# One transformer layer on one core: the FFN of two tiles made at once as split products

## The chip, the cores and the metric

The kernel runs on one core of one Trainium2 chip. The metric is the device time of one execution in microseconds, the median of several runs. TensorE (PE) multiplies matrices, VectorE (DVE), ScalarE (ACT) and GpSimd (POOL) work on rows, SyncE (SP) issues most transfers. Each engine works through its own queue in order, and the engines wait for each other by semaphores.

## What is computed

```python
# x: (2, 1024, 256), ctx: (2, 77, 192), 8 heads of 128
n = layernorm(x)
q, k, v = n @ Wq, ctx @ Wk, ctx @ Wv
attn = softmax(q_h @ k_h.T * scale)
x = x + (concat_h(attn @ v_h) @ Wo + bo)      # called x1 below
n = layernorm(x)
shared = square(relu(n @ Ws1)) @ Ws2          # 256 -> 128 -> 256
routed = 8 experts, weighted with trunc(softmax(top-2 of n @ Wr))
return x + shared + routed
```

The routed weights are truncated, so a routed part is only left where one of them reaches 1. Both kernels test at the end whether that can happen; with these inputs it does not, and that branch is not run.

## The kernel before

The 2 x 1024 rows are 16 tiles of 128, alternately of the first and the second batch row, so the parity of a tile (`par`) also names its buffers. Ahead of the tiles the weights are folded: scores of all 8 heads of a tile come from one product with `a_hi`, `a_lo` (8 x 77 = 616 columns, two halves of 308), and attention with the output weights from one product with `u_hi`, `u_lo`. Most products are made as three f32r products of a high part, which is the value rounded to f32r, and a low part, which is the rest: high x high, low x high, high x low (`three`). Making the two parts of something that TensorE has left in PSUM takes a copy on ScalarE (the high part) and then a subtraction on VectorE (the low part).

The steady loop is a pipeline over tiles. Step t does, engine by engine:

- TensorE: turns the normalised probabilities of tile t in five blocks of 128 columns (`transposes`, into `g_ps`), scores of tile t+2 (`scores`, 12 products of 308 columns, into `s_ps`), between them turns x1 of tile t-1 (`transposes_x1`, two blocks, into `o_ps`), then the FFN (`ffn`): row products of tile t-2 and hidden units of tile t-1, these as plain f32 products of 128 columns; then attention of tile t (15 products of 256 columns, into `o_ps`).
- ScalarE: copy of all five turned blocks (`pt_hi`, 640 columns), copy of the turned x1 (`g_sb`), exponentials of the second half of tile t+1 (four heads), relu of tile t-1's hidden units, exponentials of the first half of tile t+2. An exponential needs the negative row maximum of its tile.
- VectorE: the low part of the turned blocks (`pt_lo`, 640 columns), statistics of x1 and of a later x, the row maxima of tile t+2 and their scaled negatives (`neg_max`), reciprocals of the sums of exponentials, the square of the relu and its high and low part, x1 of tile t (`attended`), the result of tile t-2, reciprocals again.
- GpSimd: normalises the probabilities in halves, splits the turned x of tile t+2, adds the output bias to x (`xb_sb`), and every second step makes `rstd1` (the reciprocal standard deviation) for two tiles.

The order on each engine is written out by hand in its `step`. Tiles 14 and 15 (`LAST`, `LAST + 1`) are done behind the loop with code of their own, in which copies are cut into halves of 256 columns. VectorE's loop takes two steps per pass and waits at its head until GpSimd has made `rstd1` far enough (`rstd1_done`).

## Time and profile before

| | us |
|---|---|
| median of 3 runs | 115.1 (114.54 to 115.35) |
| the profiled execution's own time | 114.44 |
| its span in the trace | 112.6 |
| TensorE busy in the span | 107.4 (95%) |
| VectorE | 93.0 (83%) |
| ScalarE | 80.5 (71%) |
| GpSimd | 66.1 (59%) |

The granted clock of TensorE is 1.0 of full speed over the whole span, which is its level of 2.4 GHz. Matmuls overlap: a product's record lasts longer than the time until the next one starts, so TensorE's time is read from start to start. Records of VectorE and ScalarE also overlap the start of the next one a little. The time of the execution lies 1.8 us above its span.

### The profile page before, as it was taken

To read this page: it belongs to the slowest core of one execution; us is meant where nothing else is said; L and a number is where in the kernel's file an instruction comes from. 1 tells how busy PE (TensorE), PEld (TensorE's weight loads), DVE (VectorE), ACT (ScalarE), POOL (GpSimd) and SP (SyncE) were. 2 spreads that over 40 slices of the span, in tenths; PEclk is the share of its full clock that TensorE was granted. 3 is DMA by queue.
4 is the path that set the end of the run, shared out by engine and by line. 5 is a ranking of instruction groups with operands and counts; after the bars stand their busy time and mean duration, and the time that the engine had idled before them with its cause. 6 is when DMAs were issued, how large, how long until landed. Compare 5 with 4: busy or idle time off the path is not lost.

```text
span 112.6 us, 3002 instructions
## 1 busy us (share of the span) xinstructions
PE 107.4 (95%) x827; PEld 102.7 (91%) x827; DVE 93.0 (83%) x311; ACT 80.5 (71%) x336; POOL 66.1 (59%) x106
## 2 busy tenths in 40 slices
PE   6998999999999899999999999999999999999980
PEld 6997999899998799999999999999999999999840
DVE  1009889649798999999999999999999999988861
ACT  4006934997849788796979697797969798898330
POOL 2005644873553765787577667657875875269623
PEclk9999999999999999999999999999999999999999
DMA  3999999970000020004003100500140040005034
GB/s 98 282 292 403 423 400 402 409 282 13 0 6 0 0 93 3 6 14 173 0 0 141 46 0 0 186 0 0 44 143 0 0 168 19 3 0 186 0 140 146
DMA packets 6392, 12.72 MB, mean 113 GB/s; under 512 B 624, under 2 KB 3184, under 8 KB 6256
## 3 DMA queue, kind: packets, MB, share of 16 engines
q1 hardware_dynamic: 6096, 12.36, 29.9%
q10 hardware_dynamic: 288, 0.26, 0.7%
q8 instruction: 4, 0.07, 0.2%
q14 instruction: 4, 0.03, 0.1%
HBM read 8.42 MB, written 2.10 MB: 93 GB/s over the span
## 4 chain that ended last, share of the span: by engine, by line
PE 70%; DVE 7%; POOL 7%; DMA 5%; issue 4%; ACT 3%; SPq 1%; POOLq 1%; ACTq 0%; DVEq 0%
PE s_ps L422 7%; PE s_ps L423 7%; PE s_ps L424 7%; PE o_ps L422 6%; PE o_ps L423 6%; PE o_ps L424 6%; PE g_ps L483 6%; DMA wqt_sb<-in_wq_p 5%; PE f_ps L500 4%; PE o_ps L493 3%; POOL rstd L856 3%; PE g_ps L436 2%; DVE pt_lo L940 1%; ACT probs L677 1%; POOL xb_sb L809 1%
## 5 line engine op out<-in xcount | busy, mean ns | idle before, releaser
L677 ACT ACTIVATE probs<-s_ps,neg_max,rstd 128x77 f32<-128x77 f32 x112 | 42.9, 441 | 7.7 <-DVE neg_max L915 7.7
L805 POOL TENSOR_TENSOR probs<-probs,recip 128x308 f32<-128x308 f32 x27 | 19.1, 707 | 21.3 <-DVE recip L921 21.2
L422 PE MATMUL o_ps<-u_hi,pt_hi 128*128 128x256 f32 (+1 forms) x80 | 23.8, 297 | 0.0
L677 ACT ACTIVATION_READ_ACCUMULATOR probs<-s_ps,neg_max,rstd 128x1 f32 x112 | 22.6, 202 | 0.0
L424 PE MATMUL o_ps<-u_lo,pt_hi 128*128 128x256 f32 (+1 forms) x80 | 22.4, 280 | 0.0
L423 PE MATMUL o_ps<-u_hi,pt_lo 128*128 128x256 f32 (+1 forms) x80 | 22.4, 280 | 0.0
L422 PE MATMUL s_ps<-a_hi,xt_hi 128*128 128x308 f32 x64 | 22.1, 345 | 0.0
L423 PE MATMUL s_ps<-a_hi,xt_lo 128*128 128x308 f32 x64 | 19.5, 304 | 0.0
L424 PE MATMUL s_ps<-a_lo,xt_hi 128*128 128x308 f32 x64 | 19.4, 304 | 0.0
L422 PEld LDWEIGHTS o_ps<-u_hi,pt_hi 128*128 128x128 f32 (+1 forms) x80 | 15.1, 189 | 0.1
L423 PEld LDWEIGHTS o_ps<-u_hi,pt_lo 128*128 128x128 f32 (+1 forms) x80 | 15.1, 189 | 0.0
L424 PEld LDWEIGHTS o_ps<-u_lo,pt_hi 128*128 128x128 f32 (+1 forms) x80 | 15.0, 188 | 0.0
L907 DVE TENSOR_REDUCE row_max<-s_ps 128x8 f32<-128x616 f32 x16 | 12.7, 794 | 2.4 <-PE s_ps L424 2.2
L790 POOL TENSOR_TENSOR xt_lo<-xt_sb,xt_hi 128x256 fp32r<-128x256 f32 x16 | 11.7, 731 | 2.2 <-POOL xt_hi L788 0.3
L422 PEld LDWEIGHTS s_ps<-a_hi,xt_hi 128*128 128x128 f32 x64 | 12.1, 189 | 0.2 <-issue 0.2
L809 POOL TENSOR_TENSOR xb_sb<-x_sb,bo_sb 128x256 f32<-128x256 f32 x16 | 12.2, 767 | 0.0
L423 PEld LDWEIGHTS s_ps<-a_hi,xt_lo 128*128 128x128 f32 x64 | 12.1, 190 | 0.0
L424 PEld LDWEIGHTS s_ps<-a_lo,xt_hi 128*128 128x128 f32 x64 | 12.0, 188 | 0.0
L940 DVE TENSOR_TENSOR pt_lo<-g_ps,pt_hi 128x640 fp32r<-128x640 f32 x13 | 10.7, 825 | 0.8 <-ACT pt_hi L668 0.7
L668 ACT ACTIVATE pt_hi<-g_ps 128x640 fp32r<-128x640 f32 x13 | 10.0, 767 | 1.9 <-PE g_ps L483 1.8
L483 PE MATMUL g_ps<-ident,probs 128*128 128x128 f32 x66 | 10.1, 273 | 0.2 <-POOL probs L805 0.2
L1034 DVE TENSOR_REDUCE wq_mean<-wqt_sb 128x2 f32<-128x512 f32 (+1 forms) x5 | 2.9, 571 | 7.1 <-DMA wqt_sb<-in_wq_p 7.1
(172 smaller groups left out, 259.7 us busy)
## 6 DMA issues: line engine op xcount, KB each, us to landing
xt_sb<-in_xt_p SPq DMA_DIRECT2D x4, 512.0 KB, 12.0
x_sb<-in_x_p SPq DMA_DIRECT2D x4, 512.0 KB, 13.0
x_sb<-x_tr SPq DMA_DIRECT2D x7, 256.0 KB, 2.3
out<-y_sb SPq DMA_DIRECT2D x6, 256.0 KB, 2.3
wqt_sb<-in_wq_p SPq DMA_DIRECT2D x4, 256.0 KB, 6.3
wo_sb<-in_wo_p SPq DMA_DIRECT2D x1, 1024.0 KB, 10.4
...
```

The lines of the kernel that those rows point to most:

```text
L422: pe.matmul(out_ap, hi, rhs_hi, start=first, stop=False)
L423: pe.matmul(out_ap, lo, rhs_hi, start=False, stop=False)
L424: return pe.matmul(out_ap, hi, rhs_lo, start=False, stop=last)
L483: mm = pe.transpose(to, probs_of(t)[:, par, c * P:(c + 1) * P], ident[:, :])
L500: mm = pe.matmul(hidden_units(t), ws1_c[:, c, :], x1_t[:, c * P:(c + 1) * P], start=c == 0, stop=c == DCH - 1)
L668: act.activation(pt_hi[:, :], g_ps[:, 0:KC * P], ACT.Copy).then_inc(pthi_ready, 1)
L677: e = act.activation(probs_of(t)[:, par, h * TK:(h + 1) * TK], s_ps[:, 2 * par + half, (h - half * H // 2) * TK:(h - half * H // 2 + 1) * TK],
L790: pool.tensor_tensor(xt_lo[:, par, :, :], src, xt_hi[:, par, :, :].bitcast(F32), ALU.subtract).then_inc(xt_ready, 1)
L805: pool.tensor_tensor(rows, rows, recip[:, par, hs].unsqueeze(2).broadcast_to([P, H // 2, TK]), ALU.mult).then_inc(probs_ready, 1)
L809: pool.tensor_tensor(xb_sb[:, par, :], x_sb[:, t, :], bo_sb[:, :], ALU.add).then_inc(xb_ready, 1)
L907: dve.tensor_reduce(row_max[:, par, :].rearrange("p (i h) -> p i h", i=2), s_ps[:, 2 * par:2 * par + 2, 0:HALF].rearrange("p i (h k) -> p ...
L940: dve.tensor_tensor(pt_lo[:, :], g_ps[:, 0:KC * P], pt_hi[:, :].bitcast(F32), ALU.subtract).then_inc(ptlo_ready, 1)
```

## The change

The FFN of the steady loop is made for two tiles at once. The turned x1 of tile t-1 is now put behind the fifth turned block of tile t in the same bank of `g_ps`. ScalarE copies four blocks (512 columns), and then the fifth block with the turned x1 (384 columns, `tail_hi`); VectorE subtracts in the same two pieces (`pt_lo`, `tail_lo`). With high and low part of x1 of two tiles at hand, `hidden_pair` makes the hidden units of tiles t-2 and t-1 behind the attention of an even step t, as six f32r products of 256 columns with the split first weight (`ws1_hi`, `ws1_lo`, made once ahead of the loop). `rows_pair` makes the row products of the two tiles behind the attention of the next odd step. ScalarE makes the relu of the pair and its square rounded to f32r; VectorE makes the square of the pair and the low part, one instruction each. Results of two tiles are written together at the head of an even step. Tile 12 (`SINGLE`) has no partner: its hidden units are plain f32 products behind the loop, and its row products stand ahead of the attention of tile 14.

```diff
+            def hidden_pair():
+
+                for c in range(DCH):
+                    mm = three(paired_units, ws1_hi[:, c, :], ws1_lo[:, c, :],
+                               tail_hi[:, :, 1 + c, :], tail_lo[:, :, 1 + c, :], c == 0, c == DCH - 1)
+                mm.then_inc(hidden_ready, 2)
+
+            def rows_pair(t):
+
+                pe.wait_ge(h2lo_ready, t - 1)
+                for i in range(2):
+                    mm = three(paired_rows[i], h2_hi[:, 1 - i, :], h2_lo[:, 1 - i, :], ws2_hi[:, :], ws2_lo[:, :], True, True)
+                mm.then_inc(rows_ready, 2)
...
             def step(t, par):
                 transposes(t, par)
+                transposes_x1(t, par, tail_done)
                 if isinstance(t, int) and t == 1:
                     pe.wait_ge(ulastlo_ready, 1)
-                    scores(t + 2, par, ((1, 0),))
-                    transposes_x1(t, par)
-                    scores(t + 2, par, ((1, 1),))
+                    scores(t + 2, par, ((1, 0), (1, 1)))
                 else:
-                    scores(t + 2, par, ((0, 0),))
-                    transposes_x1(t, par)
-                    scores(t + 2, par, ((0, 1), (1, 0), (1, 1)))
-                ffn(t, par)
+                    scores(t + 2, par)
                 attention(t, par)
+                if isinstance(t, int) and t in (1, LAST - 1):
+                    return
+                if par == 0:
+                    hidden_pair()
+                else:
+                    rows_pair(t)
 
...
-            pairs(pe, 2, TILES - 2, step)
+            pairs(pe, 2, TILES - 4, step)
+            step(LAST - 2, 0)
+            step(LAST - 1, 1)
...
-            transposes(LAST, 0)
-            transposes_x1(LAST, 0)
-            ffn_rows(LAST - 2, 0, late_row_banks[LAST - 2])
+            pe.wait_ge(g_ready, x1_count(SINGLE))
+            hidden(SINGLE, g_sb)
+            transposes(LAST, 0, range(KC - 1))
+            rows_pair(LAST - 1)
+            pe.wait_ge(h2_ready, SINGLE + 1)
+            transposes(LAST, 0, range(KC - 1, KC))
+            transposes_x1(LAST, 0, g_done)
+            pe.wait_ge(h2lo_ready, SINGLE + 1)
+            three(late_row_banks[SINGLE], h2_hi_single[:, :], h2_lo_single[:, :], ws2_hi[:, :], ws2_lo[:, :],
+                  True, True).then_inc(rows_ready, 1)
             attention(LAST, 0)
...
+            def copy_tail(t, par):
+
+                act.wait_ge(tail_done, t + 1)
+                if chunk_alone(t):
+                    act.activation(g_sb[:, :], x1_turned, ACT.Copy).then_inc(g_ready, 1)
+                    act.activation(tail_hi[:, par, 0, :], last_turned(t), ACT.Copy).then_inc(tailhi_ready, 1)
+                    return
+                act.activation(tail_hi[:, par, :, :].rearrange("p c n -> p (c n)"), g_ps[:, PB:XO + D],
+                               ACT.Copy).then_inc(tailhi_ready, 1)
...
+            def relu_pair(t):
+                act.wait_ge(hidden_ready, t - 1)
+                act.activation(h_relu[:, :, :].rearrange("p i n -> p (i n)"), f_ps[:, 0:2 * FE], ACT.Relu).then_inc(relu_done, 2)
+
+            def hi_of_paired_squares(t):
+                wait_apart(act, relu_done, t - 1)
+                act.activation(h2_hi[:, :, :].rearrange("p i n -> p (i n)"), h_relu[:, :, :].rearrange("p i n -> p (i n)"),
+                               ACT.Square).then_inc(h2hi_ready, 2)
...
             def step(t, par):
+                units = par == 1 and not (isinstance(t, int) and t == 1)
+                if units:
+                    relu_pair(t)
                 copy_transposes(t, par)
-                copy_x1(t, g_sb)
+                copy_tail(t, par)
                 exps(t + 1, 1 - par, 1)
-                relu(t - 1, 1 - par)
-                if live(t + 2, TILES):
-                    exps(t + 2, par, 0)
+                if units:
+                    hi_of_paired_squares(t)
+                exps(t + 2, par, 0)
...
+            act.wait_ge(h2hi_ready, SINGLE)
+            relu(SINGLE, 0)
+            hi_of_squares(SINGLE)
             copy_pairs(LAST, 0)
             exps(LAST + 1, 1, 1)
...
+            def squares_pair(t):
+                dve.wait_ge(relu_done, t - 1)
+                dve.tensor_tensor(h2[:, :, :], paired_units, h_relu[:, :, :], ALU.mult).then_inc(h2_ready, 2)
+
+            def lo_of_paired_squares(t):
+                wait_apart(dve, h2_ready, t - 1)
+                dve.wait_ge(h2hi_ready, t - 1)
+                dve.tensor_tensor(h2_lo[:, :, :], h2[:, :, :], h2_hi[:, :, :].bitcast(F32),
+                                  ALU.subtract).then_inc(h2lo_ready, 2)
...
             def step(t, par, ahead=None):
+                one = isinstance(t, int) and t == 1
+                if par == 0 and live(t - 4, TILES):
+                    result(t - 4, 0)
+                    result(t - 3, 1)
+                if par == 1 and ahead:
+                    stats_x(t + ahead, par)
+                if par == 1 and not one:
+                    squares_pair(t)
+                if par == 1 and ahead:
+                    dve.wait_ge(bn1_done, t + ahead + 1)
                 lo_of_transposes(t, par)
-                stats_x1(t - 1, 1 - par)
-                if ahead:
+                lo_of_tail(t, par)
+                if par == 1 and ahead:
+                    aggregate_x(t + ahead, par)
+                maxima(t + 2, par)
+                aggregate_x1(t - 1, 1 - par)
+                reciprocals(t + 1, 1 - par, 1)
+                if par == 0 and ahead:
                     stats_x(t + ahead, par)
-                aggregate_x1(t - 1, 1 - par)
-                if ahead:
                     dve.wait_ge(bn1_done, t + ahead + 1)
-                maxima(t + 2, par)
-                if ahead:
-                    aggregate_x(t + ahead, par)
+                neg_maxima(t + 2, par)
+                if par == 1 and ahead:
+                    variance_x(t + ahead, par)
+                if par == 0:
+                    variance_pair(t)
+                    if ahead:
+                        aggregate_x(t + ahead, par)
+                    rvar_pair(t)
+                    if ahead:
+                        variance_x(t + ahead, par)
                 last_one = isinstance(t, int) and t == LAST - 1
+                if last_one:
+                    variance_x1(t - 1, 1 - par)
+                if par == 1 and not one:
+                    lo_of_paired_squares(t)
+                if last_one:
+                    rvar_x1(t - 1, 1 - par)
+                attended(t, par)
+                stats_x1(t, par)
                 if not last_one:
-                    reciprocals(t + 1, 1 - par, 1)
-                variance_x1(t - 1, 1 - par)
-                neg_maxima(t + 2, par)
-                if last_one:
-                    reciprocals(t + 1, 1 - par, 1)
-                if ahead:
-                    variance_x(t + ahead, par)
-                rvar_x1(t - 1, 1 - par)
-                squares(t - 1, 1 - par)
-                hi_of_squares(t - 1, 1 - par)
-                attended(t, par)
-                lo_of_squares(t - 1, 1 - par)
-                if last_one:
-                    return
-                if live(t - 2, TILES):
-                    result(t - 2, par)
-                reciprocals(t + 2, par, 0)
+                    reciprocals(t + 2, par, 0)
...
-            with dve.Fori(1, (TILES - TG) // 2) as j:
+            dve.wait_ge(rstd1_done, 1 + TG)
+            for t in (2, 3):
+                step(t, t % 2, TG)
+            with dve.Fori(2, (TILES - TG) // 2) as j:
                 dve.wait_ge(rstd1_done, j + TG)
                 for par in range(2):
                     step(2 * j + par, par, TG)
...
+            squares(SINGLE, 0)
             lo_of_pair(LAST, 0, 0)
             reciprocals(LAST + 1, 1, 0)
             lo_of_pair(LAST, 0, 1)
-            dve.wait_ge(g_done, LAST)
-            dve.tensor_copy(pt_hi[:, PB:PB + P], last_turned(LAST)).then_inc(pthi_last, 1)
-            lo_of_last(LAST)
+            lo_of_squares(SINGLE, 0)
+            dve.wait_ge(g_done, x1_turn_count(LAST - 1))
+            dve.tensor_copy(tail_hi[:, 0, 0, :], last_turned(LAST)).then_inc(tailhi_ready, 1)
+            lo_of_tail(LAST, 0)
...
-            result(LAST - 3, 1)
+            result(LAST - 4, 0)
             part_reciprocals(H - 2, exp_done, 2 * TILES)
             dve.wait_ge(recip_ready, 2 * TILES + 1)
             rows = probs[:, 1, HALF + 2 * TK:HK].rearrange("p (h k) -> p h k", k=TK)
             dve.tensor_tensor(rows, rows, recip[:, 1, H - 2:H].unsqueeze(2).broadcast_to([P, 2, TK]),
                               ALU.mult).then_inc(probs_last, 1)
+            result(LAST - 3, 1)
```

VectorE, from the head of its loop to the row maxima of the even step, first before, then after (`row_max` are the maxima, `y_sb` the results):

```order
L935 ISA [waits rstd1_done]
L940 TENSOR_TENSOR pt_lo<-g_ps,pt_hi 128x640 [waits pthi_ready]
L890 BN_STATS bn<-x_tr 128x6 [waits x1_ready]
L879 ISA
L879 BN_STATS bn<-x_sb 128x6
L894 BN_AGGR mv<-bn 128x2 [waits bn2_done,const_ready]
L990 REGISTER_ALU
L906 REGISTER_ALU [waits bn1_done]
L907 TENSOR_REDUCE row_max<-s_ps 128x8 [waits s_ready]
```

```order
L1051 ISA [waits rstd1_done]
L1057 ISA [waits rows_ready]
L1060 ISA [waits rvar2_done,x1_kept]
L1060 SCALAR_TENSOR_TENSOR y_sb<-f_ps,rvar,x_sb 128x256
L1051 REGISTER_ALU
L1060 ISA [waits rvar2_done,x1_kept,rows_ready]
L1060 SCALAR_TENSOR_TENSOR y_sb<-f_ps,rvar,x_sb 128x256
L1004 REGISTER_ALU
L1009 TENSOR_TENSOR pt_lo<-g_ps,pt_hi 128x512 [waits pthi_ready]
L1018 TENSOR_TENSOR tail_lo<-g_ps,tail_hi 128x384 [waits tailhi_ready]
L975 REGISTER_ALU
L976 TENSOR_REDUCE row_max<-s_ps 128x8 [waits s_ready]
```

Behind the head's wait for `rstd1_done` the low part of the turned blocks came first. Now the two results do, which waited at the end of a step before, and the low part is in two pieces.

ScalarE, from the low half of the loop's last step to the copies for tile 14, first before (the step's relu, exponentials and the copies), then after (`h_hi` is the rounded square, `probs` the exponentials):

```order
L685 ACTIVATE h_relu<-f_ps 128x128 [waits hidden_ready]
L673 REGISTER_ALU
L677 ISA [waits negmax_ready]
L677 ACTIVATE probs,s_ps<-s_ps,neg_max,rstd 128x77 x4
L312 REGISTER_ALU
L312 COMPARE_AND_BRANCH
L653 ACTIVATE pt_hi<-g_ps 128x256 [waits pt_done]
L653 ACTIVATE pt_hi<-s_ps 128x256 [waits pt_done]
```

```order
L728 ACTIVATE h_relu<-f_ps 128x256 [waits hidden_ready]
L693 ACTIVATE pt_hi<-g_ps 128x512 [waits pt_done]
L699 ACTIVATE g_sb<-g_ps 128x256 [waits tail_done]
L700 ACTIVATE tail_hi<-g_ps 128x128
L712 ACTIVATE probs,s_ps<-s_ps,neg_max,rstd 128x77 x4
L732 ACTIVATE h_hi<-h_relu 128x256 [waits relu_done,const_ready]
L712 ACTIVATE probs,s_ps<-s_ps,neg_max,rstd 128x77 [waits negmax_ready]
L712 ACTIVATE probs,s_ps<-s_ps,neg_max,rstd 128x77 x3
L720 ACTIVATE h_relu<-g_ps 128x128 [waits hidden_ready,h2hi_ready]
L724 ACTIVATE h_hi_single<-h_relu 128x128 [waits relu_done,const_ready]
L678 ACTIVATE pt_hi<-g_ps 128x256 [waits pt_done]
L678 ACTIVATE pt_hi<-s_ps 128x256 [waits pt_done]
```

In the odd steps a relu of 256 columns now stands ahead of the copy of the turned blocks and a square between the two halves of exponentials. Behind the last of these, the relu and the square of tile 12 have been put ahead of the copies for tile 14.

TensorE, from the first turned block of tile 14 to the first attention product of tile 14, first before, then after:

```order
L483 MATMUL g_ps<-ident,probs 128x128 [waits probs_ready]
L483 MATMUL g_ps<-ident,probs 128x128
L483 MATMUL s_ps<-ident,probs 128x128 [waits probs_ready]
L483 MATMUL s_ps<-ident,probs 128x128
L483 MATMUL g_ps<-ident,probs 128x128
L493 MATMUL g_ps<-ident,x_tr 128x128 [waits x1_ready]
L493 MATMUL g_ps<-ident,x_tr 128x128
L422 MATMUL s_ps<-ws_hi,h_hi 128x256 [waits h2lo_ready]
L423 MATMUL s_ps<-ws_hi,h_lo 128x256
L424 MATMUL s_ps<-ws_lo,h_hi 128x256
L422 MATMUL o_ps<-u_hi,pt_hi 128x256 [waits ptlo_ready]
```

```order
L528 MATMUL g_ps<-g_sb,ws_c 128x128 [waits g_ready]
L528 MATMUL g_ps<-g_sb,ws_c 128x128
L497 MATMUL g_ps<-ident,probs 128x128 [waits probs_ready]
...
L435 MATMUL f_ps<-ws_hi,h_hi 128x256 [waits h2lo_ready]
...
L437 MATMUL f_ps<-ws_lo,h_hi 128x256
...
L497 MATMUL g_ps<-ident,probs 128x128 [waits h2_ready]
L507 MATMUL g_ps<-ident,x_tr 128x128 [waits x1_ready]
L507 MATMUL g_ps<-ident,x_tr 128x128
L435 MATMUL s_ps<-ws_hi,h_hi_single 128x256 [waits h2lo_ready]
L436 MATMUL s_ps<-ws_hi,h_lo_single 128x256
L437 MATMUL s_ps<-ws_lo,h_hi_single 128x256
L435 MATMUL o_ps<-u_hi,pt_hi 128x256 [waits ptlo_ready]
```

The hidden units of tile 12 (`L528`), the row products of tiles 10 and 11 and a wait for tile 12's square have come into this place; the row products of tile 12 still stand last before the attention.

## Rows read from the trace of the kernel before

**Rows 1.** Windows, steady tiles: busy us of PE, PEld, DVE, ACT, POOL; clock.

```profile
54.00:89.70 35.70, 35.70 (x288) 34.85 (x287) 34.85 (x120) 29.66 (x135) 24.50 (x39) 1.00 0.13 44
```

**Rows 2.** Timeline of VectorE and ScalarE, steps 8 and 9: start us, us, engine, line, operation.

```profile
70.41 0.82 DVE L940 TENSOR_TENSOR pt_lo<-g_ps,pt_hi 128x640 fp32r<-128x640 f32 x1
...
71.48 0.41 DVE L879 BATCH_NORM_STATS2 bn<-x_sb 128x6 f32 x1
...
72.01 0.80 DVE L907 TENSOR_REDUCE row_max<-s_ps 128x8 f32<-128x616 f32 x1
...
72.82 0.15 DVE L921 RECIPROCAL recip<-s_ps 128x4 f32<-128x4 f32 x1
...
72.98 0.23 DVE L915 TENSOR_SCALAR neg_max<-row_max,rstd 128x8 f32<-128x8 f32 x1
...
73.35 0.42 ACT L677 ACTIVATE probs<-s_ps,neg_max,rstd 128x77 f32<-128x77 f32 x1 [0.69 <-DVE neg_max L915]
...
74.77 0.78 ACT L668 ACTIVATE pt_hi<-g_ps 128x640 fp32r<-128x640 f32 x1
...
75.07 0.48 DVE L980 SCALAR_TENSOR_TENSOR y_sb<-f_ps,rvar,x_sb 128x256 f32 x1
...
75.47 0.17 DVE L921 RECIPROCAL recip<-s_ps 128x4 f32<-128x4 f32 x1
...
75.58 0.82 DVE L940 TENSOR_TENSOR pt_lo<-g_ps,pt_hi 128x640 fp32r<-128x640 f32 x1
```

**Rows 3.** Timeline of TensorE, tile 3: turning, scores, FFN, attention.

```profile
43.33 0.71 PE L483 MATMUL g_ps<-ident,probs 128*128 128x128 f32 x5
...
43.79 0.39 PE L422 MATMUL s_ps<-a_hi,xt_hi 128*128 128x308 f32 x1
...
45.79 0.28 PE L422 MATMUL f_ps<-ws_hi,h_hi 128*128 128x256 f32 x1
...
46.50 0.37 PE L422 MATMUL o_ps<-u_hi,pt_hi 128*128 128x256 f32 x1
...
46.71 0.28 PE L423 MATMUL o_ps<-u_hi,pt_lo 128*128 128x256 f32 x1
...
48.35 0.71 PE L483 MATMUL g_ps<-ident,probs 128*128 128x128 f32 x5
```

**Rows 4.** Timeline of VectorE and GpSimd, step 7, the step before a loop edge.

```profile
67.67 0.15 DVE L921 RECIPROCAL recip<-s_ps 128x4 f32<-128x4 f32 x1
...
67.90 0.71 POOL L805 TENSOR_TENSOR probs<-probs,recip 128x308 f32<-128x308 f32 x1 [0.49 <-DVE recip L921]
...
69.31 0.70 POOL L799 TENSOR_TENSOR rstd<-var,pow_neg 128x2 f32 x1
```

**Rows 5.** Groups of instructions by form: count, busy us, mean ns.

```profile
L937 DVE TENSOR_TENSOR pt_lo<-s_ps,pt_hi 128x512 fp32r<-128x512 f32 x1 | 0.7, 691 | 0.6 <-ACT pt_hi L726 0.6
...
L954 DVE TENSOR_TENSOR x_tr<-o_ps,xb_sb 128x256 f32<-128x256 f32 x14 | 5.8, 413 | 0.4 <-PE o_ps L424 0.4
...
L726 ACT ACTIVATE pt_hi<-s_ps 128x512 fp32r<-128x512 f32 x1 | 0.6, 598 | 1.1 <-PE s_ps L483 1.1
...
L685 ACT ACTIVATE h_relu<-f_ps 128x128 f32<-128x128 f32 x15 | 4.3, 284 | 4.4 <-PE f_ps L500 4.3
```

**Rows 6.** Timeline from step 12 to the turning of tile 15.

```profile
90.95 0.83 DVE L940 TENSOR_TENSOR pt_lo<-g_ps,pt_hi 128x640 fp32r<-128x640 f32 x1
...
98.44 0.42 ACT L677 ACTIVATE probs<-s_ps,neg_max,rstd 128x77 f32<-128x77 f32 x1 [0.27 <-DVE neg_max L915]
...
99.89 0.44 ACT L653 ACTIVATE pt_hi<-g_ps 128x256 fp32r<-128x256 f32 x1
...
100.79 0.39 DVE L926 TENSOR_TENSOR pt_lo<-s_ps,pt_hi 128x256 fp32r<-128x256 f32 x1
...
100.83 0.38 PE L422 MATMUL o_ps<-u_hi,pt_hi 128*128 128x256 f32 x1
...
102.71 0.38 PE L483 MATMUL g_ps<-ident,probs 128*128 128x128 f32 x2
```

160 lines of the change are left out of this document (90 added, 70 removed).

## The prediction

> **What bounds the kernel now.** I read the windows first. In 35.7 us of steady tiles TensorE shows no idle time and VectorE is busy 34.85 us [rows 1]: two engines look like the bound, at about 5.1 us a tile. So I asked the timeline which of them holds the other.
>
> One round can be followed from one low-part subtraction (pt_lo) to the next [rows 2]: pt_lo at 70.41; statistics; the row maxima at 72.01; their negatives at 72.98; the four exponentials of the first half at 73.35; the copy of the turned probabilities at 74.77, the moment ScalarE is free of them; the next pt_lo at 75.58, 0.03 after that copy ends. Nothing in it waits for TensorE. Two rounds, even step to even step, take (90.95 - 70.41) / 2 = 10.27 [rows 2, 6]. The maxima of tile t+2, made in step t, thus reach back through ScalarE to the attention of t+1. VectorE's own queue is as full, so both give the same period.
>
> TensorE alone needs less [rows 3]: 0.46 to turn five blocks, 2.00 for the scores with the turned x1 in them, 0.71 for the FFN, 1.85 for the attention, 5.02 in all. Its first f32r product after plain f32 work starts the next one 0.21 later (46.50 to 46.71) where others follow at (48.35 - 46.71) / 14 = 0.117.
>
> **The change part by part.** Engine times first.
>
> TensorE: turned x1 joins the turned blocks and the FFN becomes f32r, so two of three such switches go, 2 x 0.09. FFN per pair: twelve products of 256 columns x 0.117 = 1.40, against 2 x 0.71. So 5.02 - 0.18 - 0.01 = about 4.84 a tile. Of that 0.71 the three row products are 0.35, hence the plain f32 hidden units 0.36 a tile, and half of the six split products that replace them is 0.35: the split itself gains nothing [rows 3]. The Trainium skill, page "FP8 and Floating Point Precision", section "TensorE Precision Notes", has four passes for true FP32 against one for reduced; by it three products for four would give, as an estimate, 0.09 a tile. This trace does not agree, and the sum goes by the rows.
>
> VectorE: the squares, their rounding and their rest at 128 columns go for two instructions of 256 per pair (rounding goes to ScalarE, with a relu of 256). It gains slack; but the order decides, so I follow the round again. I count from the start of one pt_lo to the next. A record's end overlaps the next start by 0.08 (y_sb 75.07 + 0.48, next 75.47 [rows 2]), which I take for ScalarE too. A small instruction takes 0.08 (two of them from the reciprocal at 72.82 to 72.98). A wait on another engine or on a result just written I put at 0.05, between the 0.03 above and the 0.12 from the end of the statistics (71.89) to the maxima.
>
> *Price of a 384-column piece.* Not in the trace. 640 columns take 0.82 and 512 take 0.69 on VectorE [rows 2, 5]; on that line 384 are 0.56. Ends: 0.41 (256 columns) and 0.69. ScalarE: 0.60 for 512, 0.28 for 128 [rows 5], so 0.49; its tail copy is ready before the tail subtraction in any case. Relu of 256: 0.39, ends 0.28 and 0.60.
>
> *Even step to odd step* (8 to 9). pt_lo 0.61, tail subtraction 0.48, then the maxima: 1.09. The scores are there: attention can start 0.74 behind its pt_lo (0.69 + 0.05), and the scores of the next step end 4.84 + 0.16 behind that (a product's record outlasts its pitch by 0.28 - 0.12 [rows 3]), so 0.74 + 5.00 - 5.17 = 0.57 behind this pt_lo. Maxima to reciprocal 0.81 [rows 2]; 0.08 to the statistics of x, which now stand before the negatives, 0.41 plus 0.05 for the wait; negatives to exponentials 0.37; exponentials 1.42; then relu of the pair, queued ahead of the copy, 0.31, copy 0.60, 0.03 to pt_lo. Sum 5.17.
>
> *Odd step to even step* (7 to 8), over the loop edge. 1.09 and 0.08 for an aggregate to the maxima, 0.81 to the reciprocal. ScalarE's path goes on 0.08 + 0.37 + 1.42, some 0.3 until the last sum is read out and its reciprocals are done (0.11 of it [75.47 to 75.58, rows 2]), and two results of 0.40 each: 4.95 in all. But the two results now stand first behind the loop's edge, and so behind its wait for the rstd of tile t+2. GpSimd makes that after the normalising and the residual of the even tile: reciprocal at 67.67, normalising from 67.90, the residual, rstd from 69.31 to 70.01 [rows 4]: 2.34. In the kernel before, pt_lo came 0.4 behind it anyway (70.41). Now 1.17 + 0.81 + 2.34 + 0.05 + 0.80 = 5.17. A pair takes 10.34, 0.07 more than before; five pairs lie between step 2 and step 12: 5 x 0.07, **+0.4**. TensorE's 2 x 4.84 = 9.68 is not reached.
>
> *Head.* The statistics of step 1 move ahead of its pt_lo (up to 0.5 late), and what left the stretch behind it brings the maxima back to within 0.1; step 2 has no results yet. New copy and subtraction of ws1 lie where ScalarE and GpSimd wait for the first turned block. **0**, ends 0 and 0.2.
>
> *Step 12 to the last exponentials.* Without statistics of x the round shrinks until TensorE sets it: scores of tile 15 end 0.74 + 4.84 + 0.16 behind pt_lo of step 12, maxima 0.05 later, then 0.89, 0.37, 1.42: 8.47. Before it is 99.89 - 90.95 = 8.94 [rows 6]. **-0.5**.
>
> *Tail.* Tile 12 has no partner. Its relu and square stand on ScalarE between those exponentials and the copies for tile 14. Before, the exponentials run from 98.44, copies follow at 99.89 and attention 14 at 100.83, 0.94 later [rows 6]. Now relu 0.33 to the square that waits for it, 0.20 until the copies may start, so the second pt_lo (100.79, 0.90 behind the exponentials) moves to 1.43. Behind it VectorE takes the rest of tile 12's squares, 0.31 later and 0.28 long (a 128-column instruction, as the relu in [rows 5]), and TensorE has tile 12's three row products (0.44 with a switch) in front of attention 14: 1.43 + 0.31 + 0.28 + 0.05 + 0.44 = 2.51. **+1.6**. Two row products of tiles 10 and 11 and hidden units of 12, also moved here, lie in TensorE's wait for this. Attention 14 itself ran 1.88 [rows 6]; without its hiccup 15 x 0.117 = 1.76: **-0.1**. From the turning of tile 15 on (102.71) TensorE's order is as before.
>
> Sum: +0.4 - 0.5 + 1.6 - 0.1 = **+1.4** on the profiled execution's 114.44 (span 112.6 and 1.8 around it): 115.8. That execution lies 0.7 under the median 115.1 of the runs shown, so against the median: **116.5**.
>
> **Rivals.**
>
> *TensorE sets the pace (faster).* VectorE loses more work than it takes on: per tile three 128-column instructions against one and a half of 256 and 384 columns. If the round of a pair falls under 9.68, ten tiles from step 2 to 12 take 48.4 instead of 51.35, -2.95, then -0.5 + 1.5: 113.1 to 113.2. The Trainium skill, "Perfetto Trace Analysis", section "Optimizing Scalar/DVE Operations", says that larger operations help a saturated engine, which would bring this about; VectorE's 34.85 of 35.7 [rows 1] speaks for it. Against it: what I count is a round through two engines in which the merged instructions do not stand, and it must lose 0.66 a pair. Chance 0.10.
>
> *The loop's wait does not decide.* If rstd is done before the results (GpSimd quicker, or the results let through), odd to even is 4.95, a pair 10.12: 5 x -0.15 = -0.8, sum +0.2, so 115.3. For it: GpSimd's chain wins by 0.22 only. Chance 0.15.
>
> *The tail is hidden.* If the last tile's products don't hold attention 14 beyond their own 0.44, the tail costs 0.4 instead of 1.6: 115.3. For it: squares may be through earlier if ScalarE reaches the relu before the exponentials of tile 15. Against it: the relu stands behind them in the queue. Chance 0.13.
>
> *The pieces are dear.* If a 384-column subtraction costs what 512 do (0.69) and each wait 0.1 more, a pair is 10.34 + 0.26 + 0.2: +2.3 instead of +0.4, 118.4. Chance 0.07.
>
> **How the numbers follow.** Forecast 0.55, rivals 0.10, 0.15, 0.13, 0.07. The time is that of the likeliest, 116.5; its own range is 115.8 to 117.4, from the ends of the 384-column price (0.13 below and above, twice a pair, mostly off the wait's path) and the square's. For eight times in ten I take 115.0 to 117.8: that holds the two rivals at 115.3 and leaves out TensorE's pace and half of the dear case. About 1% (1.15 us) is what a measurement of this kernel can tell from no change, so "same" is 113.95 to 116.25. Faster by over 1%: the first rival and the second and third together, 0.12. Within 1%: 0.15 + 0.13, and the lower edge of the forecast's range, 0.34. Slower: 0.54.
>
> **What would show it.** TensorE is to show idle time in front of the attention, about 0.3 a tile, where it has none now. pt_lo to pt_lo: 5.17 from even to odd and from odd to even, with VectorE waiting for GpSimd's rstd in front of the first result. Exponentials of tile 15 end at about the time of now, and attention 14 starts 2.5 behind them, with TensorE waiting for the low part of tile 12's squares. If the pair is under 10.0, the order on VectorE did not bind as I say; if attention 14 follows within 1.5, my tail is wrong; if TensorE is busy throughout, the first rival holds.

## The result, and the profile after

The changed kernel takes **120.45 us** (120.06 to 121.19, 4 runs), against 114.82 (114.18 to 115.35, 4 runs) of the kernel before on the same chip: ratio **1.053**, 95% interval 1.048 to 1.057. I forecast 116.5 and at most 117.8. The sign was right; the size was not: 1.4 us were expected on top, 5.6 came.

The profiled execution took 121.19, its span 119.4 against 112.6. The windows view over the stretch of [rows 1], of the changed kernel (columns: stretch, its length, then busy time and instructions of each engine, granted clock, DMA share, GB/s; rows that the argument does not need are left out of this and the later views):

```profile
54.00:89.70 35.70, 33.94 (x260) 32.07 (x260) 30.53 (x97) 27.16 (x123) 22.62 (x35) 1.00 0.12 44
```

Before, TensorE showed no idle time there and VectorE was busy 34.85 [rows 1]. Now both stand idle, TensorE 1.8 us and VectorE 5.2. No engine got more work than it can do; the engines wait for each other.

VectorE's timeline from the odd step 9 over the loop's edge into step 10, changed kernel, with one row each of TensorE (the first row product) and GpSimd (rstd):

```profile
79.46 0.69 DVE L1009 TENSOR_TENSOR pt_lo<-g_ps,pt_hi 128x512 fp32r<-128x512 f32 x1
80.63 0.77 DVE L976 TENSOR_REDUCE row_max<-s_ps 128x8 f32<-128x616 f32 x1
81.53 0.23 DVE L984 TENSOR_SCALAR neg_max<-row_max,rstd 128x8 f32<-128x8 f32 x1
81.87 0.74 DVE L1046 TENSOR_TENSOR h_lo<-h,h_hi 128x256 fp32r<-128x256 f32 x1
82.66 0.39 PE L435 MATMUL f_ps<-ws_hi,h_hi 128*128 128x256 f32 x1 [0.41 <-DVE h_lo L1046]
83.16 0.71 POOL L858 TENSOR_TENSOR rstd<-var,pow_neg 128x2 f32 x1
83.50 0.18 DVE L990 RECIPROCAL recip<-s_ps 128x4 f32<-128x4 f32 x1
84.42 0.88 DVE L1060 SCALAR_TENSOR_TENSOR y_sb<-f_ps,rvar,x_sb 128x256 f32 x2 [0.74 <-POOL rstd L858]
85.21 0.68 DVE L1009 TENSOR_TENSOR pt_lo<-g_ps,pt_hi 128x512 fp32r<-128x512 f32 x1
```

Odd to even takes 85.21 - 79.46 = 5.75 instead of the forecast 5.17, with the idle time where I had put it and named as I had named it. Even to odd takes 5.41 (pt_lo of step 8 starts at 74.05).

Where the 6.8 us of span went, by starts of pt_lo: step 2 to step 12 takes 55.35 against 51.28, **+4.1**; 2.9 of it stand in the five steps from odd to even, 1.2 in the five from even to odd. From step 12's pt_lo (95.90) to the turning of tile 15 (109.53) 13.63 against 11.76 [rows 6], **+1.9**. Behind that 9.87 and 9.89. The remaining 0.9 lies ahead of the loop: VectorE's first sum over weights starts at 9.12 instead of 8.25, waiting for a transfer that the change does not touch; from there to pt_lo of step 2 it is 31.43 us against 31.42.

One of the five runs of p1 below, the profiled one, was slow (121.25 us, granted clock 0.986 over its span, 0.91 in the first 20 us and 1.00 in the steps), so the time given for p1 is the median of the other four.

### The profile page after: what moved, and what is told of

Same layout as the page of the kernel before. It is cut to its first block, busy times and chain, and to the rows that moved or that the text cites. A ratio compares the mean times of both kernels' runs of the same rounds, so it can differ in the third digit from the quotient of the medians.

```text
span 119.4 us, 2915 instructions
## 1 busy us (share of the span) xinstructions
PE 109.0 (91%) x815; PEld 102.4 (86%) x815; DVE 90.7 (76%) x287; ACT 81.3 (68%) x339; POOL 67.0 (56%) x107
## 4 chain that ended last, share of the span: by engine, by line
DVE 26%; PE 21%; issue 18%; POOL 11%; ACT 11%; DMA 6%; DVEq 3%; SPq 1%; POOLq 1%; ACTq 0%
ACT probs L712 10%; DMA wqt_sb<-in_wq_p 6%; DVE pt_lo L1009 5%; DVE row_max L976 4%; POOL rstd L917 3%; DVE bn L940 3%; PE s_ps L435 3%; PE s_ps L437 2%; PE s_ps L436 2%; POOL xb_sb L868 2%; DVE u_lo L1115 2%; DVE neg_max L984 2%; PE g_ps L449 2%; POOL probs L864 2%; DVE tail_lo L1018 1%
## 5 line engine op out<-in xcount | busy, mean ns | idle before, releaser
L712 ACT ACTIVATION_READ_ACCUMULATOR probs<-s_ps,neg_max,rstd 128x1 f32 x112 | 24.4, 218 | 0.0
L435 PE MATMUL s_ps<-a_hi,xt_hi 128*128 128x308 f32 x64 | 21.1, 329 | 0.0
L435 PE MATMUL o_ps<-u_hi,pt_hi 128*128 128x256 f32 x64 | 19.1, 298 | 1.3 <-DVE pt_lo L1009 1.3
L437 PE MATMUL o_ps<-u_lo,pt_hi 128*128 128x256 f32 x64 | 17.9, 279 | 0.0
L436 PE MATMUL o_ps<-u_hi,pt_lo 128*128 128x256 f32 x64 | 17.9, 279 | 0.0
L435 PEld LDWEIGHTS o_ps<-u_hi,pt_hi 128*128 128x128 f32 x64 | 12.0, 188 | 3.2 <-DVE pt_lo L1009 2.9
L436 PEld LDWEIGHTS o_ps<-u_hi,pt_lo 128*128 128x128 f32 x64 | 12.0, 188 | 0.0
L437 PEld LDWEIGHTS o_ps<-u_lo,pt_hi 128*128 128x128 f32 x64 | 12.0, 188 | 0.0
L693 ACT ACTIVATE pt_hi<-g_ps 128x512 fp32r<-128x512 f32 x13 | 8.1, 621 | 4.6 <-PE g_ps L497 4.6
L1009 DVE TENSOR_TENSOR pt_lo<-g_ps,pt_hi 128x512 fp32r<-128x512 f32 x13 | 8.9, 688 | 0.5 <-ACT pt_hi L693 0.4
```

The costliest lines, as they stand in the source:

```text
L435: pe.matmul(out_ap, hi, rhs_hi, start=first, stop=False)
L436: pe.matmul(out_ap, lo, rhs_hi, start=False, stop=False)
L437: return pe.matmul(out_ap, hi, rhs_lo, start=False, stop=last)
L693: act.activation(pt_hi[:, :], g_ps[:, 0:PB], ACT.Copy).then_inc(pthi_ready, 1)
L712: e = act.activation(probs_of(t)[:, par, h * TK:(h + 1) * TK], s_ps[:, 2 * par + half, (h - half * H // 2) * TK:(h - half * H // 2 + 1) * TK],
L1009: dve.tensor_tensor(pt_lo[:, :], g_ps[:, 0:PB], pt_hi[:, :].bitcast(F32), ALU.subtract).then_inc(ptlo_ready, 1)
```

## The experiments

Each ratio is to the kernel before on the same chip. The kernels ran on several chips, on which the kernel before has medians from 114.0 to 114.8, so a difference of a few tenths between two rows of the column of times shows nothing by itself; the steps do. The step columns are pt_lo to pt_lo, steps 8 to 9 and 9 to 10. Edits are shown in short, with `...` where lines are cut.

| kernel | us | ratio | even to odd | odd to even |
|---|---|---|---|---|
| before | 114.0 to 114.8 | 1 | 5.17 | 5.07 |
| the change | 120.45 | 1.053 | 5.41 | 5.75 |
| e1, wait for rstd at the negatives | 120.51 | 1.051 | 5.50 | 5.70 |
| e2, rstd made earlier | 119.73 | 1.047 | 5.42 | 5.75 |
| e4, nobody waits for the low part | 119.93 | 1.045 | 5.43 | 5.75 |
| u1, VectorE's loop written out | 119.86 | 1.050 | 5.77 | 5.26 |
| u2, the same on the kernel before | 114.55 | 1.003 | 5.02 | 5.11 |
| e6, results ahead of the edge | 119.62 | 1.051 | 5.65 | 5.40 |
| u3, u1 + e2 + e3 | 118.98 | 1.042 | 5.78 | 5.25 |
| s2, u1 + e4 | 117.90 | 1.034 | 5.42 | 5.23 |
| s1, statistics behind the negatives | 117.58 | 1.032 | 4.85 | 5.77 |
| p1, reciprocals behind the negatives | 119.52 | 1.043 | 5.24 | 5.75 |
| s3, u1 + e1 + low part early | 116.85 | 1.023 | 5.67 | 4.84 |
| e3, end reordered | 119.51 | 1.044 | 5.41 | 5.75 |
| t3, end reordered further | 118.92 | 1.041 | 5.42 | 5.75 |
| s4, s3 + s1 + e3 | 113.71 | 0.995 | 5.02 | 4.90 |
| l1, s4 with the loop kept | 118.22 | 1.034 | 5.50 | 5.70 |
| t2, s4 with the end of t3 | 113.13 | 0.989 | 5.01 | 4.89 |

### Is it the wait for rstd, or the low part? (e1, e2, e4)

e1 moves the wait on VectorE, e2 the work on GpSimd. e4 takes TensorE's wait for the low part away; in its row products the high part stands in the low part's place, so it leaves out the low part's share of the rows:

```diff
e1, VectorE's loop
-                dve.wait_ge(rstd1_done, j + TG)
                 step(2 * j, 0) ...
                     result(t - 4, 0); result(t - 3, 1)
                     ...
+                    dve.wait_ge(rstd1_done, j + TG)
                     neg_maxima(t + 2, par)
e2, GpSimd's even step
                 normalise(t, par, 1)
+                rstd_x(i)
                 residual(t, par)
-                rstd_x(i)
e4, rows_pair
-                pe.wait_ge(h2lo_ready, t - 1)
+                pe.wait_ge(h2hi_ready, t - 1)
-                    mm = three(paired_rows[i], h2_hi[:, 1 - i, :], h2_lo[:, 1 - i, :], ...
+                    mm = three(paired_rows[i], h2_hi[:, 1 - i, :], h2_hi[:, 1 - i, :], ...
```

> The changed kernel (120.45 us), with VectorE's wait for the rstd of tile t+2 taken from the loop's head, where it stands ahead of the two results, to just ahead of the negatives of the maxima, which are the first to use it. Theory 'edge': the results wait for GpSimd's rstd and hold the even step's pt_lo. In the trace of the change one such edge has the row products at 71.50 (done about 72.4), rstd done at 72.70, results 73.25 and 73.68, pt_lo 74.05, while the copy that pt_lo needs is done at 73.55. Without the wait pt_lo comes 0.03 behind the copy: 73.58, 0.47 earlier at each of five edges, -2.0 to -2.4: 118.2 us (118.0 to 118.6), odd step to even step 5.3 instead of 5.75. Rival 'low part': TensorE's wait for the low part of the paired squares sets the edge and the results only seem to: -0.3 at most, 120.2. Rival 'queue': VectorE's queue is full and what is won at the edge comes back in the even step: even to odd grows from 5.42 by what odd to even loses, 120.4.

> The changed kernel, with the rstd on GpSimd made ahead of the residual of the even tile instead of behind it, nothing moved on VectorE. The residual took 0.91 us there in the trace of the change, so rstd is done about 0.8 earlier, 71.9 instead of 72.70. Theory 'edge': first result 0.55 behind that at 72.45, second 72.9, pt_lo 73.55 by the copy: -0.47 at five edges, 118.2 us (118.0 to 118.7), as much as with the wait moved. Rival 'low part': no change beyond 0.3, 120.2. If the serial work of VectorE's queue behind the wait were the cost and not the release itself, also 0.5 or less in all.

> The changed kernel, where the paired row products take the high part of the squares in place of the low part (the same number and size of products; VectorE still makes the low part, nobody waits for it). What is left out: the low part's share of the rows. Theory 'edge': the row products start 0.4 earlier at each odd step and the next copies too, but the results still wait for rstd: within 0.3 of the change, 120.4 us (120.1 to 120.6). Rival 'low part': -0.4 at six odd steps, 118.0 to 118.4.

Theory "edge", by which the wait for rstd holds the results, fell. Without the wait the edge takes 5.70, with an earlier rstd 5.75. In e2 only the edge that leads into the loop is shorter (5.37 instead of 5.70), and the step behind it is 0.26 longer; from step 2 to step 12 e2 takes 55.27 against 55.35. Its rows over the edge from step 9 to step 10 show why:

```profile
80.74 0.89 POOL L858 TENSOR_TENSOR rstd<-var,pow_neg 128x2 f32 x1
81.95 0.18 DVE L991 RECIPROCAL recip<-s_ps 128x4 f32<-128x4 f32 x1
82.87 0.88 DVE L1061 SCALAR_TENSOR_TENSOR y_sb<-f_ps,rvar,x_sb 128x256 f32 x2 [0.74 <-PE f_ps L437]
```

rstd is done at 81.63, before the last reciprocal starts, and the first result still comes 0.92 behind that reciprocal, as in the change (84.42 - 83.50). Nor did the low part alone shorten any of the steps in the table (5.43, 5.75); of e4's 0.5 us 0.37 come from the end (below). What holds the results is seen in the chain of waits of e1, over the same edge (start, time, what; DVEq is VectorE's own queue: branch, registers, waits; the pieces of idle time between are left out):

```profile
82.83 0.05 DVE recip L992
82.91 0.06 DVEq L1188
83.20 0.06 DVEq L1188
83.33 0.06 DVEq L1059
83.44 0.02 DVEq L1061
83.51 0.10 DVEq L1062
83.66 0.07 DVE y_sb L1062
```

L1188 is the loop itself, L1059 to L1062 the waits and addresses of `result`, which hold the loop's register. One behind the other, with the engine idle, they take 83.66 - 82.83 = 0.83. The change's own chain is 0.92 long, and there rstd is done (83.16 + 0.71 = 83.87) before the queue is through the branch (83.93) and shows the wait for it (L1051, 83.98):

```profile
83.50 0.05 DVE recip L990
83.58 0.06 DVEq L1186
83.88 0.05 DVEq L1186
83.98 0.05 DVEq L1051
84.08 0.06 DVEq L1057
84.19 0.02 DVEq L1059
84.26 0.10 DVEq L1060
84.42 0.07 DVE y_sb L1060
```

The timeline gives this idle time to rstd, as the last of the other engines to come, and in e1 and e2 to TensorE's row products; in all three it was VectorE's own queue. In the kernel before the same branch is run at the same edge, but pt_lo stands first behind it and waits for ScalarE's copy anyway [rows 2].

### Is it VectorE's queue? (u1, u2, e6, u3)

```diff
u1 (u2: the same in the kernel before)
-            with dve.Fori(2, (TILES - TG) // 2) as j:
+            for j in range(2, (TILES - TG) // 2):
e6, VectorE's step
-                if par == 0 and live(t - 4, TILES):
-                    result(t - 4, 0)
-                    result(t - 3, 1)
...
                     reciprocals(t + 2, par, 0)
+                if par == 1 and not one and not last_one:
+                    result(t - 3, 0)
+                    result(t - 2, 1)
```

> The changed kernel (120.45 us), with VectorE's loop over steps 4 to 11 written out step by step with constants; order, waits and their places stay, the wait for rstd ahead of the results included. In the kernel with that wait moved the edge stayed at 5.70 us: the first result came 0.83 behind the last reciprocal's start, with the loop's branch and the waits that hold a register's value run one after the other by VectorE's queue. New theory 'queue': that queue work, not the rstd, is the price of the edge. Written out, a wait sits in its instruction and there is no branch; the one edge that was already written out (step 11 to 12) takes 5.28. So 5.28 instead of 5.75 at four edges, -1.9, and even to odd a little shorter (its negatives stand behind such a wait, 0.16), up to -0.2 at four steps: 117.8 to 118.6 us. Rival 'rstd': the wait is still there, within 0.4 of 120.4.

> The kernel before, with VectorE's loop written out in the same way. By 'queue' its edge hides the branch and the waits already, since pt_lo stands first there and waits for ScalarE's copy: odd to even 5.17 and even to odd 5.07 stay, between 0 and -0.6: 114.0 to 114.6 against 114.5. If the queue cost the kernel before as much (-1.9 or more: 112.6 or less), it would not explain why the change is slower.

> The changed kernel, loop kept, with the two results put at the end of the odd step, ahead of the loop's edge instead of behind it. By 'queue' the branch then runs while VectorE is busy with the results. Last reciprocal at 83.50 in the trace of the change, row products done by 83.75, first result about 84.1 (three waits with registers stay in front of it), pt_lo 84.9 instead of 85.21: -0.3 at four edges, 119.2 us (118.8 to 119.6). By 'rstd' (the results no longer stand behind that wait) it would have to give no more than moving the wait gave: 120.4.

> The changed kernel with VectorE's loop written out, GpSimd's rstd ahead of the residual and the end reordered. 'Queue': the sum of the three, -1.9 to -2.5, then the rstd that is next to hold the results (0.21 of waiting at the edge that was written out) and the end -0.9: 116.3 to 117.3 us. If TensorE's wait for the low part bounds the edge once the rest is gone, the rstd gives nothing: 117.3 to 117.7. 'Rstd': 119.0.

The edge did what "queue" says, 5.26 as expected, with its wait for rstd in place; the time did not: even to odd grew from 5.41 to 5.77, so a pair is 11.03 instead of 11.16. e6 gave the same picture (5.40 and 5.65) and stayed just above its range. u2 shows that writing out is no gain by itself. A second limit, nearly as long, stands behind the first. The chain of waits of u1, from one step into the next:

```profile
70.24 0.90 DVE h_lo L1046
71.18 0.39 PE f_ps L435
72.14 0.55 PE g_ps L497 x5
72.69 0.22 PE g_ps L507 x2
72.91 0.14 PE s_ps L435
74.65 0.04 DVE row_max L976
75.53 0.41 DVE bn L940
75.96 0.47 DVE neg_max L984
76.55 0.59 ACT probs L712 x3
```

The low part of the paired squares (h_lo) ends late; TensorE's row products wait for it; the turning, and then the scores of tile t+2, are late by as much; the maxima wait for these; the statistics stand ahead of the negatives, and these, 0.46 long, end with GpSimd's normalising; then exponentials, copy, pt_lo of the odd step and the next h_lo. A ring is such a round of waits, through several engines, that closes on itself one pair of steps later. I call the one over the edge ring A (11.16 a pair) and this one ring B (11.03). In u1 the first result does wait for rstd, 0.32 long, since the queue no longer holds it; but u3, with rstd early, is not better in the loop than u1 (5.78 and 5.25) and far from the 116.3 to 117.3 expected, so ring B sets the pair there.

### Two rings (s2, s1, s3, p1)

s2 is u1 and e4 together. The others:

```diff
s1, VectorE's even step (before: statistics ahead of neg_maxima)
                 neg_maxima(t + 2, par)
+                stats_x(t + ahead, par)
s3 on top of u1 and e1, VectorE's odd step
-                reciprocals(t + 1, 1 - par, 1)
                 neg_maxima(t + 2, par)
+                lo_of_paired_squares(t)
+                reciprocals(t + 1, 1 - par, 1)
                 variance_x(t + ahead, par)
-                lo_of_paired_squares(t)
p1, VectorE's even step (statistics stay ahead)
-                reciprocals(t + 1, 1 - par, 1)
                 stats_x(t + ahead, par)
                 neg_maxima(t + 2, par)
+                reciprocals(t + 1, 1 - par, 1)
```

> The changed kernel with VectorE's loop written out and the low part of the paired squares replaced by the high part in the row products, so that TensorE does not wait for it (left out: the low part's share of the rows). Each alone gave 0.5 to 0.6 us (119.86, 119.93). 'Two rings': both are opened, the edge stays 5.26 and even to odd comes back from 5.77 to 5.45, a pair 10.72 instead of 11.16; with the end's 0.4 that the low part alone gave: 117.9 us (117.4 to 118.4), more than the sum of the two. Rival 'sum': the two gains only add, 119.3. Rival 'third cause': no better than either, 119.8.

> The changed kernel (120.45 us), with the statistics of x in the even step put behind the negatives of the maxima, as they stood before the change, instead of ahead of them; nothing else. Theory 'two rings': a pair of steps is held by two rings of nearly equal length. Ring A (11.16 us) closes over the loop's edge on VectorE's queue. Ring B (11.03, seen alone with the loop written out) goes low part of the paired squares, row products, turning, scores, maxima, statistics, negatives, exponentials, squares, pt_lo, negatives, low part. The even step's statistics (0.41) and the longer negatives behind them (0.46 against 0.20) lie in both, so this shortens both: exponentials 0.5 earlier, pt_lo of the odd step 0.4 earlier (VectorE's work before it then binds), a pair 10.75, five pairs -2.0: 118.4 us (117.9 to 119.0). Rival 'VectorE is full': the statistics only change places, 120.0 to 120.5.

> The changed kernel with VectorE's loop written out, its wait for rstd taken to the negatives, and the low part of the paired squares made ahead of the last reciprocals of the tile instead of behind the negatives and these, so that it comes before GpSimd's normalising starts (released by those reciprocals). All of the work is done. By the trace the low part ended 0.27 behind the end of a GpSimd instruction each time; ahead of GpSimd's work it should take about 0.4 or less and not 0.74 to 0.95, TensorE's wait of 0.42 goes, edge 4.9 to 5.2, even to odd 5.45 to 5.65, a pair 10.55 to 10.7: 117.3 us (116.9 to 118.2). If the low part is as long there, GpSimd is not what holds it, and the time stays at 119 to 119.9.

> The changed kernel, with the statistics of x kept ahead of the negatives in the even step, and the reciprocals that release GpSimd's normalising put behind the negatives. It tells what of the 0.57 that the statistics cost at each even step is their own time and what is the lock by GpSimd: with the reciprocals ahead, the negatives took 0.33 to 0.46 and end with GpSimd's normalising, without that 0.23. 'GpSimd holds VectorE': negatives 0.2 earlier done, reciprocals' 0.08 no longer ahead of them, even to odd 5.15 instead of 5.42: five times -0.27, 119.1 us (118.8 to 119.4). Rival 'only the statistics' own time': negatives stay at 0.33 or more, 120.0 to 120.4.

s2 settles it: each edit alone gave 0.5 to 0.6, both 2.55, a pair of 10.65. (Within the traces, from pt_lo of step 2 to pt_lo of step 13, it is 0.52 and 0.35 alone and 2.40 together.) With both rings open GpSimd's rstd does hold the edge: in s2 the first result starts at 80.67, 0.04 behind the end of rstd (79.93 + 0.70), and the edge takes 5.23. In s3, where that wait stands at the negatives, the first result starts 0.11 behind the last reciprocal (80.73 against 80.62) and the edge takes 4.84. s1 gave 2.9, more than expected: even to odd fell to 4.85 while the edge stayed. s3 does all the work and gave 3.6; h_lo took 0.42 instead of 0.74. p1 gave the negatives 0.23 instead of 0.33 and even to odd 0.17 less, and in time 0.93 where 1.35 was expected: of the 0.56 that the statistics cost even to odd (5.41 against 4.85 in s1), 0.17 is the lengthened negatives and their place, the rest their own time.

Why h_lo was long: GpSimd in the change over the same time as VectorE's rows above, and then both engines in s4, where h_lo stands ahead:

```profile
81.63 0.70 POOL L864 TENSOR_TENSOR probs<-probs,recip 128x308 f32<-128x308 f32 x1 [0.83 <-DVE recip L990]
```

```profile
66.85 0.43 DVE L1048 TENSOR_TENSOR h_lo<-h,h_hi 128x256 fp32r<-128x256 f32 x1
67.45 0.70 POOL L864 TENSOR_TENSOR probs<-probs,recip 128x308 f32<-128x308 f32 x1 [1.32 <-DVE recip L992]
```

In the change h_lo is issued at 81.87, GpSimd's normalising ends at 82.33, h_lo 0.28 behind that, at 82.61. Started ahead of it, it takes 0.43. The Trainium skill, page "SBUF — State Buffer", section "SBUF: two separate sides", says that VectorE and GpSimd share a pair of ports under an exclusive lock, which concerns among others a VectorE operation with two inputs in SBUF (as h_lo has) against a GpSimd operation that reads SBUF, and that the one that starts first holds the pair for its whole instruction. The rows of the change agree: GpSimd starts first there, and h_lo ends only behind it. In s4 the two do not overlap (66.85 + 0.43 = 67.28, then 67.45).

### The end of the program (e3, t3)

```diff
e3, behind the loop: ScalarE, VectorE, TensorE
-            relu(SINGLE, 0); hi_of_squares(SINGLE)
             copy_pairs(LAST, 0)
+            relu(SINGLE, 0); hi_of_squares(SINGLE)
...
-            squares(SINGLE, 0)
             lo_of_pair(LAST, 0, 0); ...; lo_of_pair(LAST, 0, 1)
-            lo_of_squares(SINGLE, 0)
+            squares(SINGLE, 0)
             ...; lo_of_tail(LAST, 0)
+            lo_of_squares(SINGLE, 0)
...
-            three(late_row_banks[SINGLE], ...)
             attention(LAST, 0)
+            three(late_row_banks[SINGLE], ...)
t3, on top of e3: TensorE, ScalarE, TensorE (VectorE's squares and low part of tile 12 also go further back)
-        late_hidden = {SINGLE: g_ps[:, XO + D:XO + D + FE], ...
+        late_hidden = {SINGLE: s_ps[:, 1, D:D + FE], ...
...
-            pe.wait_ge(h2_ready, SINGLE + 1)
             transposes(LAST, 0, range(KC - 1, KC))
...
-            relu(SINGLE, 0); hi_of_squares(SINGLE)
             exps(LAST + 1, 1, 1)
+            relu(SINGLE, 0); hi_of_squares(SINGLE)
...
             attention(LAST, 0)
-            three(late_row_banks[SINGLE], ...)
             transposes(LAST + 1, 1); ...; hidden(LAST - 1, g_sb)
+            three(late_row_banks[SINGLE], ...)
```

> The changed kernel, with the end reordered alone: ScalarE copies the turned blocks of tile 14 ahead of relu and square of tile 12, VectorE takes the two low parts of tile 14 ahead of that tile's squares and its low part last, and TensorE makes tile 12's row products behind attention 14 instead of ahead of it. Theory 'tail': exponentials of tile 15 end at 104.8, attention 14 starts at 107.66, 2.9 later; now about 1.0 later, 105.8. The turning of tile 15 (109.53 in the trace of the change) then waits for the last normalising of tile 15 (108.7): -0.8 to -0.9, 119.6 us (119.3 to 119.9). Rival 'all of it comes back': turning 15 moves with attention 14, -1.9: 118.6. Rival 'the end hides it': relu and square of tile 12 still stand ahead of tile 15's last exponentials, and the end moves less than 0.3: 120.2.

> The changed kernel (120.45 us) with that end and nothing else. The end reordered alone gave -0.94 (119.51). By 'tail' another -0.5 to -0.8: 118.9 us (118.6 to 119.1), which would be the +1.5 to +1.7 that tile 12 without a partner costs. Rival: 119.3 to 119.7, as with the first reordering.

Both as expected: 0.94 and 1.53. In the change, TensorE and VectorE at this place:

```profile
106.42 0.70 POOL L864 TENSOR_TENSOR probs<-probs,recip 128x308 f32<-128x308 f32 x1 [1.58 <-DVE recip L990]
106.57 0.70 DVE L1036 TENSOR_TENSOR h_lo_single<-h,h_hi_single 128x128 fp32r<-128x128 f32 x1
107.32 0.38 PE L435 MATMUL s_ps<-ws_hi,h_hi_single 128*128 128x256 f32 x1 [1.28 <-DVE h_lo_single L1036]
```

The low part of tile 12, 128 columns, took 0.70, again until GpSimd was done, and attention 14 stood behind it. In s4, where it comes later, it took 0.28. In t3 the stretch from step 12's pt_lo to the turning of tile 15 is 11.71, as before (11.76), so that the whole **+1.9** of this stretch is gone; 0.8 of it comes back behind that turning (10.65 instead of 9.87). Ring B costs time in the same stretch too: in e4 step 12 to step 13 takes 4.58 instead of 4.95.

### All of it (s4, l1, t2)

> All that the theory of two rings points to, in one kernel that does all of the work: loop written out, wait for rstd at the negatives, low part ahead of the reciprocals, statistics of x behind the negatives, and the end reordered. A pair near 10.2, five pairs -4.5 to -5, the end -0.9 (the low part's 0.4 there in part once more): 115.0 us (114.3 to 116.0), about the kernel before (114.5). If a third ring stands just behind the two, 116.5 or more.

> The kernel with all edits, but VectorE's loop kept: wait for rstd at the negatives, low part ahead of the reciprocals, statistics behind the negatives, end reordered. By 'queue' the loop's edge (branch and register waits, 0.8 us between the last reciprocal and the first result, in series with both results) stands again at four edges. Without ring B the edge comes to about 5.35 against 4.90, even to odd stays at 5.0 or gives 0.1 back: 4 x 0.35 to 4 x 0.45, 115.3 us (115.0 to 115.7). If the wait for rstd was the price of the edge: 113.7 to 114.0.

> The kernel with all of the theory's edits (113.71 us), and the end taken further: tile 12's hidden units lie in a bank of their own (that of tile 14's second half of scores), so that the turning of tile 14's last block no longer waits for their squares; ScalarE takes tile 12's relu and square behind the last exponentials of tile 15, and TensorE makes its row products behind the turning of tile 15. In the trace of the kernel with all edits attention 14 starts 0.6 behind its second pt_lo, held by that wait, and the last probabilities of tile 15 come at 102.0, with 0.6 us of relu and square ahead of their exponentials; tile 15 is turned from 102.18. Theory 'tail': what was left of the +1.9 there is the single tile 12 in front of others in three queues; tile 15 is turned from about 101.6, and the end moves -0.5 to -0.8: 113.0 us (112.8 to 113.3). Rival: tile 12's rows, now late, end last instead, or the rest of the tail is the exponentials themselves: within 0.2 of 113.7.

s4 is better than expected, 113.71, ratio 0.995 (0.993 to 0.998). The windows view of s4, as above:

```profile
54.00:89.70 35.70, 35.70 (x288) 35.58 (x287) 33.02 (x107) 30.93 (x137) 25.12 (x40) 1.00 0.14 50
```

TensorE is never idle; a pair takes 5.02 + 4.90 = 9.92, and TensorE's products fill it one behind the other (9.92 from the turning at 73.09 to that at 83.01). t2 brings **113.13 us**, ratio 0.989 (0.984 to 0.993): faster than the kernel before by about 1%, and clear of 1. l1 differs from s4 by the loop alone, and 4.5 us are back where I expected 1.6. VectorE and GpSimd in l1:

```profile
70.36 0.18 DVE L992 RECIPROCAL recip<-s_ps 128x4 f32<-128x4 f32 x1 [0.26 <-ACT probs L712]
71.20 0.88 DVE L1062 SCALAR_TENSOR_TENSOR y_sb<-f_ps,rvar,x_sb 128x256 f32 x2 [0.66 <-issue]
74.07 0.73 DVE L986 TENSOR_SCALAR neg_max<-row_max,rstd 128x8 f32<-128x8 f32 x1
```

```profile
74.08 0.70 POOL L864 TENSOR_TENSOR probs<-probs,recip 128x308 f32<-128x308 f32 x1 [0.95 <-DVE recip L992]
```

Here nothing but the queue ("issue") stands ahead of the results: 0.84 from reciprocal to result. And the register wait ahead of the negatives (0.22 from the reciprocal's start to theirs, 0.10 in s4) makes them come when GpSimd is starting; they take 0.73 instead of 0.23. So the queue costs twice: by its own time, and by what it lets GpSimd overtake. The second cost goes, by s1, with the place of the wait and not with the loop's edge: s1 has the loop too, but with the wait at its head, and there the negatives start 0.15 behind the reciprocal, take 0.23, and even to odd takes 4.85 instead of 5.50. The loop with its wait at the head and the low part early was not run.

## Why the prediction was wrong

- **Odd step to even step, the failed step:** "A wait ... I put at 0.05", used for the wait at the loop's edge. Its two ends, 0.03 and 0.12, came from rows where the wait sits in an instruction of a busy engine. With the engine idle, and branch and register waits one behind the other, it is 0.92 from the last reciprocal to the first result. Of my two paths I took GpSimd's (5.17) over ScalarE's (4.95). ScalarE's was the right one: it had 0.11 for reciprocal to result, and with 0.92 in that place it is 4.95 + 0.81 = 5.76; measured 5.75. Where the queue is taken out, both paths come within 0.11 of what I had: 5.23 with the wait for rstd (s2), 4.84 without it (s3), and the change's own last edge (step 11 to 12), which already stood outside the loop, takes 5.28.
- **"VectorE waiting for GpSimd's rstd"** was found in the trace as foretold, and was still not the cause (e1, e2); that the view names it so was luck. The rival "the loop's wait does not decide" had the cause half right, and the wrong time: 115.3, since it too had no price for the queue.
- **Even step to odd step:** 5.17 against 5.41. The statistics ahead of the negatives were priced at their 0.41 and 0.05. Up to the start of the negatives (76.53 against maxima at 75.11) it is 1.42 instead of 1.35; they last 0.33 instead of 0.23 [rows 2], since GpSimd starts between, and the exponentials start 0.47 behind them instead of 0.37; and pt_lo comes 1.04 behind the exponentials (from the relu's start at 78.42 to 79.46) instead of 0.94, held by VectorE's own order. p1 shows the part of the negatives (0.23 there, even to odd 0.17 shorter); the rest is read from the trace.
- **Not in the prediction at all:** TensorE's wait for the low part. I followed a round through VectorE and ScalarE and wrote that VectorE gains slack; the round through TensorE, 11.03, was never added up. Alone it gives most of the loss: u1, with the edge at 5.26, still takes 54.84 from step 2 to step 12, against 55.35 in the change and 51.28 before.
- **Step 12 to the last exponentials, -0.5:** measured 104.77 - 95.90 = 8.87 against 8.94, so -0.1. TensorE came late to the scores, as in the loop (row products at 93.83 instead of 93.4).
- **Tail, +1.6:** attention 14 starts 107.77 - 104.77 = 3.00 behind the exponentials; I had 2.51. Most of the difference is the low part at 0.28, which took 0.70. The mechanism held, and reordering (t3) gave back 1.53.
- **The rival "TensorE sets the pace"** could have come true: s4 shows it, at 9.92 a pair, not 9.68 (turning and scores take 2.47 a tile, I had 2.28). s4 got there with VectorE's loop written out and another order on it. The Trainium skill, page "Perfetto Trace Analysis", section "Optimizing Scalar/DVE Operations", says that larger operations can improve throughput where an engine is saturated. The trace agrees as to busy time: VectorE's is 9.62 a pair in the change (68.31 to 79.46), 9.98 before (65.35 to 75.58). The time hung on the rounds.
- **Head, 0:** held. The 0.9 there is the late transfer; behind it the head takes 31.43 against 31.42.
